# Layer 1 of a graph network: node tiles of mixed type against units of one type

**Trace summary.** One profiled execution on the slowest core, in us unless ns is written; L12 is line 12 of the kernel. 1 busy time (PEld: TensorE's weight loads), 2 busy tenths in 40 slices (PEclk: granted clock), 3 DMA queues, 4 the chain that ended last, 5 costly groups with the idle time before them and its releaser, 6 DMA issues. The chain is left out here.

```text
span 9669.5 us, 143500 instructions
## 1 busy us (share of the span) xinstructions
PE 6727.3 (70%) x31455; PEld 4810.6 (50%) x31456; DVE 4440.7 (46%) x11054; ACT 2973.9 (31%) x8856; POOL 4084.7 (42%) x3711
## 2 busy tenths in 40 slices
PE   6566666557977777777766666666589466666698
PEld 4344444334645555554644444444478344444566
DVE  7433333254236666665346665566621432323433
ACT  0344444322223433343213333333322122222333
POOL 1488888700015555551424444444122366556000
PEclk9888888768988888887877787777799666667799
DMA  3699999821245555551435555555243333334100
GB/s 132 163 191 186 188 191 188 149 96 37 121 149 161 168 164 165 164 162 27 145 119 148 145 148 146 148 145 146 57 148 105 104 106 104 104 104 104 24 10 20
DMA packets 624544, 1229.15 MB, mean 127 GB/s; under 512 B 110349, under 2 KB 391917, under 8 KB 612660
## 3 DMA queue, kind: packets, MB, share of 16 engines
q0 software_dynamic: 310288, 726.09, 31.6%
q1 hardware_dynamic: 307588, 495.30, 16.2%
q10 hardware_dynamic: 6560, 6.55, 0.2%
HBM read 995.94 MB, written 231.59 MB: 127 GB/s over the span
## 5 line engine op out<-in xcount | busy, mean ns | idle before, releaser
L2023 POOL DMA_INDIRECT rows<-l_kv,index_staged x1708 | 1652.9, 968 | 2321.0 <-DVE messages L2343 1016.0
L1046 POOL DMA_INDIRECT gcn_sums<-out,target x806 | 1308.5, 1623 | 283.2 <-issue 160.5
L2133 PE MATMUL sum<-messages,hot 128*128 128x260 f32 (+1 forms) x3416 | 1159.3, 477 | 64.0 <-DVE sums L2290 38.9
L2109 PE MATMUL q<-queries,spread 128*128 x5136 | 862.5, 328 | 361.7 <-DVE rows L2266 187.7
L2929 POOL DMA_INDIRECT rows<-l_h,index_staged x854 | 819.8, 960 | 598.8 <-issue 359.3
L2109 PEld LDWEIGHTS q<-queries,spread 128*128 128x128 bf16 x5136 | 581.1, 116 | 612.3 <-issue 450.8
L2133 PEld LDWEIGHTS sum<-messages,hot 128*128 128x128 f32 x3416 | 720.4, 231 | 204.5 <-DVE sums L2290 65.6
L2082 ACT ACTIVATE messages<-rows,messages 128x64 f32<-128x64 f32 (+1 forms) x3392 | 785.2, 323 | 44.8 <-issue 43.8
L3034 PE MATMUL sum<-rows,hot 128*128 128x258 f32 x1708 | 660.0, 538 | 117.9 <-DVE sums L3169 59.5
L2290 DVE TENSOR_TENSOR sums<-sums,sum 128x260 f32 (+1 forms) x854 | 361.0, 423 | 744.8 <-remote 403.1
L1066 PE MATMUL g<-same,hot 128*128 128x128 f32 x1612 | 315.2, 371 | 531.9 <-issue 339.1
(11 more groups left out here) (469 smaller groups left out, 11360.9 us busy)
## 6 DMA issues: line engine op xcount, KB each, us to landing
window<-gcn_rows SPq DMA_DIRECT2D x806, 128.0 KB
rel<-slot_rel SPq DMA_DIRECT2D x326, 256.0 KB
l_kv<-stage SPq DMA_DIRECT2D x26, 2048.0 KB, 6.3
src_row<-in_src_row SPq DMA_DIRECT2D x62, 832.0 KB
first_part<-in_L_ffn_first SPq DMA_DIRECT2D x32, 1030.0 KB
rows<-l_kv,index_staged POOLq DMA_INDIRECT x1708
edge_attr<-in_attr SPq DMA_DIRECT2D x124, 208.0 KB
parts<-gcn_sums SPq DMA_DIRECT2D x35, 640.0 KB
```

The lines of the kernel that those rows point to most:

```text
L1046: pool.indirect_dma_start(out=copies[m], out_offset=bass.IndirectOffsetOnAxis(ap=target[:, u, j:j + 1], axis=0), in_=out[:, u, j, :], in_o ...
L2023: pool.indirect_dma_start(out=rows[:, u * 2 + n, j, :], out_offset=None, in_=table, in_offset=bass.IndirectOffsetOnAxis(ap=staged[:, u, n ...
L2109: ins = pe.matmul(q_ps[g % QUERY_BANKS][:, r, :], spread[:, t[1] * 2 + n, g * RUN % U + r, :], qs[:, bass.ds(tile, 1), m, :], start=m == 0 ...
L2133: ins = pe.matmul(sum_ps[g % 2][:, 0:W], hot[:, n, j, :], messages[:, n, j, :, :].rearrange("p h d -> p (h d)"), start=r == 0, stop=r == R ...
```

**Timings so far.**

| | us |
|---|---|
| time, median of 3 executions | 9669.45 |
| lowest and highest of them | 9663.97, 9683.74 |
| the profiled execution's own time | 9671.27 |
| its span in the profile | 9669.5 |
| TensorE (PE) busy | 6727.3 (70%) |
| VectorE (DVE) busy | 4440.7 (46%) |
| ScalarE (ACT) busy | 2973.9 (31%) |
| GpSimd (POOL) busy | 4084.7 (42%) |
| bytes moved by DMA | 1229.15 MB |

**Computes.**

```python
D, N_HEADS, D_K, N_RELS = 256, 4, 64, 8
xn = _layernorm(x)                                   # [3125, 256]
k = typed(xn, k_linears)[node_type, n]               # x @ W[type], row by row
v = typed(xn, v_linears)[node_type, n]
q = typed(xn, q_linears)[node_type, n]
# for every edge (src, relation r, dst), per head:
#   score   = q[dst] . (k[src] @ relation_att[r]) * relation_pri[r] / sqrt(64)
#   message = v[src] @ relation_msg[r]
# softmax of the scores over a node's edges, weighted sum of the messages
```

**Patch.** The nodes are sorted by type into 28 units of 128, each of one type; the last unit of a type has unused lanes. `order_types` (in place of the small phase, and with the normalization) stores the normalized rows to DRAM, counts the nodes of each type before each node with two matmuls, and works out on VectorE for each slot the node it comes from (`source`) and the row it goes to (`target`), and each unit's type. `typed_tables` gathers each unit's rows by indirect DMA, transposes them, multiplies with the weights of the unit's type only, which are picked by a register, relates as before, and scatters the unit's table rows of 16 KB to their nodes by indirect DMA from GpSimd. Unused lanes go to spare rows behind the table. Queries are scattered in float32 to DRAM, loaded back in node order, and split into three bf16 parts there. The loop is unrolled; keys and values have two PSUM buffers. The masks, the masked copies and the sums over four types are gone.

```diff
+class TypeOrder:
+    def __init__(self, k, ph):
+        self.units = (NPAD + TYPES * (P - 1)) // P
+        assert self.units % 2 == 0
+        self.nodes = k.nc.dram_tensor("typed_nodes", [NPAD, D], F32, kind="Internal").ap()
+        self.queries = k.nc.dram_tensor("typed_queries", [NPAD + self.units * P, D], F32, kind="Internal").ap()
+        self.source, self.target = (ph.sb(n, [P, self.units], I32) for n in ("unit_source", "unit_target"))
+        self.unit_type = ph.sb("unit_type", [P, self.units], I32)
+def order_types(k, ph, order, ahead, gains, eps=1e-5):
...
+    E, NU, T = TYPES, order.units, TILES
+    U, G = UNROLL, TILES // UNROLL
...
+    with nc.Block() as block:
+        @block.sync
+        def _(sp):
+            sp.dma_start(types[:, :], a["type_lanes"]).then_inc(typed, 16)
+            sp.dma_start(skip[:, :], a["L1_gnn_skip"].to_broadcast([P, E])).then_inc(skipped, 16)
+            ahead.begin(sp, a)
+            for g in range(G):
+                sp.wait_ge(normal, (g + 1) * U)
+                sp.dma_start(order.nodes[g * GROUP:(g + 1) * GROUP, :].rearrange("(t p) d -> p t d", p=P),
+                             xn[:, g * U:(g + 1) * U, :]).then_inc(nodes_stored, 16)
+            sp.wait_ge(nodes_stored, 16 * G)
...
+        @block.tensor
+        def _(pe):
+            pe.wait_ge(consts, 6)
+            pe.wait_ge(told, 1)
+            flat = kinds[:, :, :].rearrange("p t e -> p (t e)")
+            pe.matmul(lanes_ps[:, :, :].rearrange("p t e -> p (t e)"), before_me[:, :], flat, start=True, stop=True)
+            pe.matmul(tiles_ps[:, :, :].rearrange("p t e -> p (t e)"), ones[:, :], flat, start=True, stop=True
+                      ).then_inc(counted, 1)
+            pe.wait_ge(hot_full, 2)
+            for v in range(T):
+                ins = pe.matmul(inverse_ps[:, 0:2 * NU], hot_lane[:, v, :],
+                                by_unit[:, v, :, :].rearrange("p c u -> p (c u)"), start=v == 0, stop=v == T - 1)
+            ins.then_inc(inverse_full, 1)
...
+            dve.wait_ge(typed, 16)
+            step(dve.tensor_copy(types_f[:, :], types[:, :]))
+            for y in range(E):
+                ins = dve.tensor_scalar(kinds[:, :, y], types_f[:, :], float(y), None, ALU.is_equal)
+            step(ins)
+            dve.sem_inc(told, 1)
+            for g in range(1, G):
+                measure(g)
+                invert(g - 1)
+            invert(G - 1)
+            dve.wait_ge(consts, 6)
+            step(dve.memset(ends[:, :, :], 0.0))
+            dve.wait_ge(counted, 1)
+            for e in range(E):
+                step(dve.tensor_tensor_scan(ends[:, e, 1:T + 1], ones[:, 0:T], tiles_ps[:, :, e], 0.0, ALU.mult, ALU.add))
+            step(dve.tensor_tensor(rank[:, :, :], ends[:, :, 0:T], lanes_ps[:, :, :].rearrange("p t e -> p e t"), ALU.add))
+            step(dve.tensor_scalar(units[:, :], ends[:, :, T], float(P - 1), None, ALU.add))
+            step(dve.tensor_copy(units_i[:, :], units[:, :]))
+            step(dve.tensor_scalar(units_i[:, :], units_i[:, :], P.bit_length() - 1, None, ALU.logical_shift_right))
+            step(dve.tensor_copy(units[:, :], units_i[:, :]))
+            step(dve.tensor_tensor_scan(unit_end[:, :], ones[:, 0:E], units[:, :], 0.0, ALU.mult, ALU.add))
+            step(dve.tensor_tensor(first[:, :], unit_end[:, :], units[:, :], ALU.subtract))
+            step(dve.scalar_tensor_tensor(rank[:, :, :], first[:, :].unsqueeze(2).to_broadcast([P, E, T]), float(P),
+                                          rank[:, :, :], ALU.mult, ALU.add))
+            step(dve.tensor_tensor(work[:, :, :], rank[:, :, :], kinds[:, :, :].rearrange("p t e -> p e t"), ALU.mult))
+            step(dve.tensor_reduce(slot[:, :], work[:, :, :].rearrange(by_tile), AX.X, ALU.add))
+            step(dve.tensor_copy(slot_i[:, :], slot[:, :]))
+            step(dve.tensor_scalar(unit_i[:, :], slot_i[:, :], 7, None, ALU.logical_shift_right))
+            step(dve.tensor_copy(unit[:, :], unit_i[:, :]))
+            step(dve.scalar_tensor_tensor(lane[:, :], unit[:, :], -float(P), slot[:, :], ALU.mult, ALU.add))
+            shape = [P, T, NU]
+            step(dve.tensor_tensor(by_unit[:, :, 0, :], unit_no[:, :].unsqueeze(1).to_broadcast(shape),
+                                   unit[:, :].unsqueeze(2).to_broadcast(shape), ALU.is_equal))
+            step(dve.tensor_tensor(by_unit[:, :, 1, :], by_unit[:, :, 0, :], visit[:, :].unsqueeze(2).to_broadcast(shape),
+                                   ALU.mult))
+            dve.tensor_scalar(by_unit[:, :, 0, :], by_unit[:, :, 0, :], k.lane_col[:, 0:1], None, ALU.mult
+                              ).then_inc(hot_full, 1)
+            shape = [P, T, P]
+            dve.tensor_tensor(hot_lane[:, :, :], k.lane_iota[:, :].unsqueeze(1).to_broadcast(shape),
+                              lane[:, :].unsqueeze(2).to_broadcast(shape), ALU.is_equal).then_inc(hot_full, 1)
+            shape = [P, NU, E]
+            step(dve.tensor_tensor(passed[:, :, :], unit_no[:, :].unsqueeze(2).to_broadcast(shape),
+                                   unit_end[:, :].unsqueeze(1).to_broadcast(shape), ALU.is_ge))
+            step(dve.tensor_reduce(number[:, :], passed[:, :, :], AX.X, ALU.add))
+            step(dve.tensor_scalar(number[:, :], number[:, :], float(E - 1), None, ALU.min))
+            step(dve.tensor_copy(order.unit_type[:, :], number[:, :]))
+            dve.wait_ge(squashed, 1)
+            step(dve.tensor_tensor(gains[:, :, :], kinds[:, :, :], skip[:, :].unsqueeze(1).to_broadcast([P, T, E]), ALU.mult))
+            dve.wait_ge(inverse_full, 1)
+            lane_of, visit_of = inverse_ps[:, 0:NU], inverse_ps[:, NU:2 * NU]
+            step(dve.tensor_scalar(empty[:, :], visit_of, 0.5, None, ALU.is_lt))
+            step(dve.tensor_scalar(node[:, :], visit_of, -1.0, float(P), ALU.add, ALU.mult))
+            step(dve.tensor_tensor(node[:, :], node[:, :], lane_of, ALU.add))
+            step(dve.tensor_scalar(order.source[:, :], node[:, :], 0.0, None, ALU.max))
+            step(dve.tensor_tensor(empty[:, :], empty[:, :], unused[:, :], ALU.mult))
+            step(dve.tensor_tensor(order.target[:, :], node[:, :], empty[:, :], ALU.add))
+            dve.wait_ge(ahead.loaded, 32)
+            dve.wait_ge(ahead.blocked, 16 * 8)
+            p4 = ahead.pri[:, :, :].unsqueeze(3).to_broadcast([P, KK, RELS, P])
+            for o in range(KK):
+                dve.scalar_tensor_tensor(ahead.blocks[:, 0, o, :, :], ahead.blocks[:, 0, o, :, :], 1.0 / HD ** 0.5,
+                                         p4[:, o, :, :], ALU.mult, ALU.mult).then_inc(sorted_out, 1)
+            dve.wait_ge(sorted_out, 2)
...
+def typed_tables(k, ahead, order, qs, table):
+    nc = k.nc
+    HD = D // L1_HEADS
+    NU = order.units
+    COUPLES = NU // 2
+    AHEAD, RING, KEPT, J = 4, 4, 4, 8
+    U, G = UNROLL, TILES // UNROLL
+    SPLIT = NU - 1 - 2 * G
     with k.phase() as ph:
...
+        work = ph.sb("work", [P, 16, D])
+        rows, results = work[:, 0:2 * RING, :], work[:, 2 * RING:2 * (RING + KEPT), :]
+        loads, rest = [work[:, n * U:(n + 1) * U, :] for n in range(2)], work[:, 2 * U:3 * U, :]
+        xT = ph.sb("xT", [P, NU, KK, P])
+        kvT = ph.sb("kvT", [P, 2, 2, KK, P])
...
         def job(j):
...
+            return j // 4, j // 2 % 2, j % 2
+        def parts(g):
+            return [qs[:, g * U:(g + 1) * U, m, :] for m in range(3)]
         with nc.Block() as block:
+            @block.gpsimd
+            def _(pool):
+                def gather(p):
+                    if p >= RING:
+                        pool.wait_ge(turned, p - RING + 1)
+                    for u in (2 * p, 2 * p + 1):
+                        pool.indirect_dma_start(
+                            out=rows[:, u % (2 * RING), :], out_offset=None, in_=order.nodes,
+                            in_offset=bass.IndirectOffsetOnAxis(ap=order.source[:, u:u + 1], axis=0)
+                        ).then_inc(rows_in[p % RING], 16)
+                def keep(p):
+                    pool.wait_ge(q_out, p + 1)
+                    for u in (2 * p, 2 * p + 1):
+                        pool.indirect_dma_start(
+                            out=order.queries,
+                            out_offset=bass.IndirectOffsetOnAxis(ap=order.target[:, u:u + 1], axis=0),
+                            in_=results[:, u % (2 * KEPT), :], in_offset=None).then_inc(kept[p % KEPT], 16)
+                for p in range(AHEAD):
+                    gather(p)
+                for s in range(NU):
+                    if s + AHEAD < COUPLES:
+                        gather(s + AHEAD)
+                    if s < COUPLES:
+                        keep(s)
+                    for n in range(2):
+                        pool.wait_ge(outs[n], (s + 1) * (J // 2))
+                    pool.indirect_dma_start(
+                        out=table.rearrange("(n r) d -> n (r d)", r=RELS),
```

(279 more changed lines are left out.)

115 lines of the change are left out of this document (4 added, 111 removed).

**Outcome.** New time over old: 0.9792, so faster.

The changed kernel takes 9471.68 us (median of 8 executions, 9456.03 to 9481.35); the kernel before takes 9670.71 us in the executions beside them. The ratio is 0.9792, with a 95% interval of 0.9781 to 0.9803: 199 us less. The profiled execution has a span of 9455.3 us.

What follows compares the result with a forecast made beforehand. The prediction took TensorE to bound the projection stage: 405 us become at most 235, so 170 go, while the sort adds 20, the last scatter some 5 and register loads a little. It forecast 9515 us, between 9465 and 9575.

Steps and rivals of the forecast that it cites:

- The stage is bound by TensorE: Projection stage, 2600 to 2700 us: TensorE busy 97.6 of 100 us at full clock, DMA share 0.30.
- the gain lies on the path: Old projection stage: all 405 us on the path, since attention's first gather (2819.4 us) follows the last store (2801.0).
- The counter-case: New units: half clock or slower scatters, 16.5 us each, 462 us for 28, kernel about 9750 us; slower by over 0.2%: 0.03.
- The old turn: Old projection loop: two tiles take 31.1 us, about 11.9 of it keys and values; thirteen turns are 405 us.
- The new unit: New projection loop: at most 8.4 us a unit, 235 us for 28; keys and values 3.0 us at 0.19 a record.
- The sort: Ahead of the projections: some 35 chained small VectorE operations and 25 matmuls in front, estimated to add 20 us.
- Register loads on TensorE: In the new units: may add a fraction of a us a unit.
- The scatters fit: New units: scatters cost GpSimd 1 to 2 us each; a unit's store should fit in 8 us with two buffers.
- The tail term: End of the new projection stage: the last scatter and its wait add some 5 us.

**Why the prediction was right, and 43 us too careful.**

The prediction was 9515 us in a range from 9465 to 9575; the kernel took 9471.7 us. That is 199 us less than before, where 155 were forecast.

**The main cause is the number of projection matmuls.** The kernel before multiplied every tile with the weights of all four types. With three of the four products left out of the old loop, and nothing else changed, it took 9469.4 us. With each product done four times in the new loop it took 9683.6 us, against 9664.9 for the kernel before in the executions beside both. What else the change brings nearly cancels: in the traces the front is 5.1 us longer, the tail behind the last store 6.7 us longer, and the stage, from the first key matmul to the last store, is 15 us shorter than that of the old loop with one type's products (215.7 against 230.7 us).

**The stage is bound by TensorE, and the gain lies on the path: right, with a second limit close behind.** TensorE was busy for 97.6 of 100 us before and 99.95 of 100 after, both at the full clock, and over the whole stage for 97% before and 95% after. The counter-case, a clock falling to half in units broken up by waits, came about at two places only. The first unit's keys and values ran at half clock (3.75 us in place of 2.05). And after ScalarE and VectorE had waited for a store, TensorE had stood still for 4.07 us, and its next 8 records took 3.87 us, where 8 take 1.99 at 2.4 GHz:

```profile
2505.72 1.99 PE L2861 MATMUL related<-relation_blocks,kvT 64*128 64x512 f32 x8
...
2511.13 1.29 DVE L2807 COPY stage<-related 128x512 f32<-128x512 f32 x2 [5.60 <-DMA l_kv<-stage,unit_target]
...
2511.78 3.87 PE L2861 MATMUL related<-relation_blocks,kvT 64*128 64x512 f32 x8 [4.07 <-ACT stage L2759]
...
2515.58 2.63 PE L2848 MATMUL kv<-xT,unit_w 128*128 128x128 f32 x16
```

With the keys and values behind them the half clock cost 2.5 us here.

**The old turn was mis-sized, by 26 us over the stage.** The prediction took 31.1 us for a turn of two tiles in the old loop, with 11.9 us of keys and values, and 405 us in all; the stage took 430.7. The copies of keys and values in the trace recur every 33.19 us, and the products themselves take 14.1 us. The row that it read began at the edge of the window that was asked for and counted 55 records, where the program issues 64; the whole group, and its 64 records in 14.08 us, shows in a window that opens earlier:

```profile
2602.63 14.08 PE L2646 MATMUL kv<-masked,typed_w 128*128 128x256 f32 x64
2616.55 7.07 PE L2654 MATMUL q<-typed_w,masked 128*128 128x256 f32 x32
```

A record (half a float32 matmul) with 256 columns thus costs 0.22 us, and not 0.19.

**The new unit was a ceiling, and 19 us above the truth over the stage.** A unit of 128 nodes was put at 8.4 us, 235 us for 28, with 3.0 us of keys and values at the old price of a record. Their 16 records take 1.95 us, or 0.12 each, since they have 128 columns in place of 256. The ceiling was named as one, but the forecast used it as the value. With 0.9 us of queries, 0.3 of transposes and 3.9 of relations that is 7.0 us a unit, or 195 us; the 21 us from there to the measured 215.7 are the start and waits, which the forecast did not have. So two errors met, units 40 us too dear and waits left out, and that their sum is only 19 us is luck.

The waits lie in the second half. The last 14 units take 7.0 us on average, where the shortest of them, with keys, values and relations alone, take 5.9; that makes 15 us, waits and the matmuls slowed by them. At 2 MB every 5.9 us the stores alone are 355 GB/s, and from 2490 to 2510 us, just ahead of the longest wait for a store (5.6 us), the DMA engines' share was 1.00. The scatter is not the whole reason: with plain stores in its place 10 of these 15 us were left, and the DMA engines' share was 0.98 to 1.02 around the longest wait. So the stage no longer has TensorE alone as its limit once the queries are done. That the DMA engines are the other one is read from these rows and was not tested by itself; ScalarE and VectorE also split the queries in this stretch.

The Trainium skill, FP8 and Floating Point Precision, section "TensorE Precision Notes", says that a true float32 product goes through the array in four passes. By its figure a 256-column matmul would be an estimated 0.43 us at 2.4 GHz. The trace agrees: 14.08 us for 32 matmuls is 0.44 us each.

**The sort was put at 20 us and cost 5.1 net.** Its chain takes 13 us, all on the path, as the timeline of the changed kernel shows:

```profile
2349.73 0.93 DVE L2589 TENSOR_TENSOR_SCAN ends<-ones,tile_totals 128x25 f32<-128x25 f32 x4
...
2356.26 3.48 DVE L2615 TENSOR_TENSOR hot_lane<-lane_iota,lane 128x3200 bf16<-128x3200 f32 x1
...
2362.34 0.19 DVE L2634 TENSOR_TENSOR unit_target<-node,empty 128x28 int32<-128x28 f32 x1
...
2366.66 1.02 POOL L2687 DMA_INDIRECT work<-typed_nodes,unit_source  x1 [32.92 <-POOLq L77]
...
2372.84 3.75 PE L2848 MATMUL kv<-xT,unit_w 128*128 128x128 f32 x16 [0.89 <-ACT xT L2731]
```

Against the kernel before, the row statistics ahead of the chain take 4.1 us more (20.3 against 16.2), of which 2 are a wait for a memset on GpSimd, and from the scaled relation blocks to the first key matmul, with the first gather and transposes, it is 2.6 us more (7.9 against 5.3). But the statistics start 14.6 us sooner: 13.0, 4.1 and 2.6 less 14.6 are the 5.1. The step that failed is that the prediction read the sort as added, and overlooked that the change also removes a phase: with the small phase for types and weights put back, the first key matmul came 12.6 us later.

**Register loads on TensorE: no cost to be seen.** TensorE is busy for 99.95 of 100 us in the window that holds them.

**The scatters fit: right, with 13.5 us to pay.** GpSimd issues one in 0.95 us, the low end of the 1 to 2 us forecast, and a unit's store fitted into 8.1 us. With plain stores in their place the stage was 5.6 us shorter and the tail behind it 7.9 us. The tail term of 5 us was about right (6.7).

The four mis-sizings add up: 26 us for the old turn, 19 for the unit, 15 for the front, less 2 for the tail, are 58 us. The prediction's own terms gave 145 us, and its figure of 155 leaned a little lower; 145 and 58 are the 203 us of the traces.

**What to carry to other kernels.**

Where a stage is bound by TensorE and multiplies with weights that are masked away afterwards, price the wasted products first: a sort on the chip of 3,125 rows cost 13 us here, and the phase that it could share gave 12.6 us back. Ask what goes with the removed code, phases and their serial DMA issues too, and not only what comes in. Once the bound engine's work has shrunk, set the bytes of a step against its new length: here, at 2 MB every 5.9 us, the DMA engines stood at a share of 1.00 and TensorE began to wait. When a duration is read from a timeline, compare the count in the row with the count that the program issues; a group at the edge of the window is cut.

**What the runs showed of the hardware.**

VectorE stood still behind a GpSimd memset. In the changed kernel two tiny instructions are issued while GpSimd clears the relation blocks:

```profile
2330.23 3.51 POOL L2443 MEMSET relation_blocks<- 128x4096 f32 x1
...
2331.51 2.25 DVE L2563 TENSOR_SCALAR std<-mv 128x5 f32<-128x5 f32 x1
2331.59 2.19 DVE L2575 CAST types_f<-types 128x25 f32<-128x25 int32 x1
```

Both end within 0.05 us of the memset's end at 2333.74 us. In the kernel before, the same cast started 0.5 us before the memset's end, took 0.56 us and ended 0.03 us behind it. With the memset put into a phase of its own, ahead of them, the same two took 0.17 us each. The statistics that run ahead of them beside the memset were not slowed (0.45 us for five aggregates in both). The Trainium skill, SBUF — State Buffer, section "Who interferes with whom", says that a cast or a tensor_scalar can need the port pair that VectorE shares with GpSimd, and then waits for the whole GpSimd instruction. These rows agree. It cost about 2 us here.

A scatter of 128 rows of 16 KB is as cheap for GpSimd to issue (0.95 us) as a gather of 128 rows of 2 KB (0.95 us). But the phase behind it opens later: 16.2 us passed from the last scatter's issue to the next phase's first instruction, and 8.3 us with a plain store of the same 2 MB. What of the 7.9 us is landing and what is GpSimd's part in ending a phase was not taken apart.
